# Preparing the node stage's weights and first rows inside the last round of the edge stage

### What does this kernel compute?

```python
h = concat([x[src], edge_attr], 1)             # 5000 x 640; x is first normed and relu'd (pre-LN)
h = relu(h @ W1 + b1) @ W2 + b2                # 5000 x 1280
agg = segment_mean(h, dst)                     # 10000 x 1280
z = concat([x, agg], 1)                        # x normed and relu'd here too
out0 = relu(z @ W3 + b3) @ W4 + b4             # W3 1792 x 640, W4 640 x 512
x1 = x + out0
```

### What does the change do?

The edge stage's loops on POOL, SP, ACT and DVE run over 4 rounds, and the fifth is written out (`round_(end, False)`). In it nothing is gathered, normed or transposed for a sixth round. Instead:

- SP, before the store of tile 3, loads W3's upper part and W4 (five DMAs) into the row buffer `X` and the attribute buffer `attr`, both free by then. Before the stores of tiles 4 and 5, once the low parts of W3 (W4) are made, it loads the first (second) 512 node rows into `X`.
- After the last block of the hidden layer ACT and DVE split W3 into the place of W1's parts, which nothing reads any more; after tile 4's rows they split W4 in the same way.
- DVE takes the statistics of the first 4 row tiles after tile 5 and of the other 4 after tile 6; ACT norms the first 4 after tile 6 and the other 4 after tile 7 and the last carry.

The node stage uses the same `X`, and W1's place for its weights; its own buffers for them are gone. It has no preamble of loads, statistics, norms and splits: PE transposes at once. DVE instead of POOL clears half of `XB`, and POOL no longer waits for weights and biases; ACT and DVE wait for the biases ahead of the loop. The numbering of rows and semaphores follows.

```diff
-def turn_plan(r, t):
+def node_weights(tile):
+    flat = tile[:, :, :].rearrange("p k n -> p (k n)")
+    return (flat[:, 0:KF * IN].rearrange("p (k n) -> p k n", k=KF),
+            flat[:, KF * IN:KF * IN + KI * F].rearrange("p (k n) -> p k n", k=KI))
+
+def turn_plan(r, t, end):
     during = ((0, 1), (2, 3), (4,), ())[t % GROUP]
+    if t >= GROUP and isinstance(r, int) and r == end:
+        during = ()
     return (r, 1, during) if t < GROUP else (r + 1, 0, during)
...
+        raw = [(X[:, b, :, :].rearrange("p j f -> p (j f)"), spare[:, b * F:(b + 1) * F]) for b in range(2)]
...
@@ edge stage, POOL
-                with pool.Fori(0, ER) as r:
+                with pool.Fori(0, end) as r:
@@ edge stage, SP, last round
+                for t in range(2 * GROUP):
+                    if t == 3:
+                        sp.wait_ge(tp_ready, ER * (2 * KI))
+                        load_weights(sp)
+                    if t in (4, 5):
+                        sp.wait_ge(w_lo, 2 * (t - 3))
+                        sp.dma_start(X[:, t - 4, :, :], group_rows(a["x"], t - 4, F)).then_inc(rows_loaded[t - 4], 16)
+                    store(end, t)
@@ edge stage, ACT
+                def weights_hi(q, hi):
+                    act.wait_ge(w_loaded[q], (48, 32)[q])
+                    act.copy(wide(hi)[:, HEAD], raw[q][0]).then_inc(w_hi, 1)
+                    act.copy(wide(hi)[:, TAIL], raw[q][1]).then_inc(w_hi, 1)
...
+                    if not following:
+                        act.wait_ge(hid_ready, ER * (2 * KH))
+                        weights_hi(0, W3h)
                     for t in range(4, 8):
                         edge_rows(r, t)
+                        if not following:
+                            if t == 4:
+                                weights_hi(1, W4h)
+                            elif t == 6:
+                                last_root(0)
+                                last_norm(0)
+                            elif t == 7:
+                                last_root(1)
                     carry_out(r, 7)
+                    if not following:
+                        last_norm(1)
@@ edge stage, DVE
+                    if not following:
+                        weights_lo(0, W3l, W3h)
                     for t in range(4, 8):
                         edge_rows(r, t)
+                        if not following:
+                            if t == 4:
+                                weights_lo(1, W4l, W4h)
+                            elif t == 5:
+                                last_stats(0)
+                            elif t == 6:
+                                last_scale(0)
+                                last_stats(1)
+                            else:
+                                last_scale(1)
                     sums(r, 7)
@@ node stage
-        X = sb("X", [P, 2, GROUP, F])
+        X = l0["X"]
-        W3h, W3l = sb("W3h", [P, KF, IN], F32R), sb("W3l", [P, KF, IN], F32R)
-        W4h, W4l = sb("W4h", [P, KI, F], F32R), sb("W4l", [P, KI, F], F32R)
+        W3h, W4h = node_weights(l0["W1h"])
+        W3l, W4l = node_weights(l0["W1l"])
@@ SP
-                for b in range(2):
-                    load(b, b)
-                sp.dma_start(W3raw, ...).then_inc(w3_loaded, 16)
-                sp.dma_start(W4raw, ...).then_inc(w_loaded, 16)
-                sp.wait_ge(init, 2)
+                sp.wait_ge(room, 1)
@@ POOL
-                pool.memset(XB[:, 1, :, :], 0.0).then_inc(init, 1)
-                pool.wait_ge(w_loaded, 48)
-                pool.wait_ge(init, 2)
+                pool.wait_ge(init, 1)
@@ ACT
-                root(0)
-                for i in range(GROUP):
-                    norm_rows(0, 2 * i)
-                split_on_act(act, W3raw, W3h[:, :, :], w3_loaded, 16, w_hi)
                 turned_rows(0, range(2 * KF))
-                split_on_act(act, W4raw, W4h[:, :, :], w_loaded, 48, w_hi)
+                act.wait_ge(w_loaded, 32)
@@ DVE
-                for i in range(GROUP):
-                    stats(0, 0, 2 * i)
-                mean(0)
-                scale(0)
-                split_on_dve(dve, W3raw, W3h[:, :, :], W3l[:, :, :], w_hi, 1, w_lo)
+                dve.memset(XB[:, 1, :, :], 0.0).then_inc(room, 1)
                 turned_rows(0, range(2 * KF))
-                split_on_dve(dve, W4raw, W4h[:, :, :], W4l[:, :, :], w_hi, 2, w_lo)
+                dve.wait_ge(w_loaded, 32)
@@ PE, turn_rows
-                        if c == 0:
-                            pe.wait_ge(h_ready, r * GT + (GROUP * b + GROUP))
+                        if c == 0 and not (isinstance(r, int) and r == 0):
+                            pe.wait_ge(h_ready, (r - 1) * GT + (GROUP * b + GROUP))
```

More of the change, by code:

```diff
@@ L504, in layer0_edges @@
     sum_stored = sem("b_stored")
+    rows_loaded = [sem("b_n0"), sem("b_n1")]
+    w_loaded = [sem("b_w3"), sem("b_w4")]
+    w_hi, w_lo = sem("b_whi"), sem("b_wlo")
+    n_step, n_var, n_std, n_norm, n_h = (sem("bn_" + n) for n in ("step", "var", "std", "norm", "h"))
     with ExitStack() as st:
@@ L547, in _, with store @@
                     sp.dma_start(attr[:, b, :, :], a["attr_win"][:, b, :, :]).then_inc(attr_loaded[b], 16)
-                with sp.Fori(0, ER) as r:
+                def store(r, t):
+                    sp.wait_ge(sum_scaled, (r * (2 * GROUP) + t) * 2 + 2)
+                    sp.dma_start(T0[bass.ds((r * (2 * GROUP) + t) * P, P), :], T[:, :]).then_inc(sum_stored, 16)
+                with sp.Fori(0, end) as r:
                     for t in range(2 * GROUP):
@@ L610, in _, with last_root, last_norm, round_ @@
                 transposed(0, 0, range(KI))
[L611 removed]
+                def weights_hi(q, hi):
+                    act.wait_ge(w_loaded[q], (48, 32)[q])
+                    act.copy(wide(hi)[:, HEAD], raw[q][0]).then_inc(w_hi, 1)
+                    act.copy(wide(hi)[:, TAIL], raw[q][1]).then_inc(w_hi, 1)
+                def last_root(b):
+                    n = slice(GROUP * b, GROUP * b + GROUP)
+                    act.wait_ge(n_var, GROUP * b + GROUP)
+                    act.activation(stt["std"][:, n], stt["mv"][:, n, 1], ACT.Sqrt, bias=keep["eps"][:, 0:1]).then_inc(n_std, 1)
+                def last_norm(b):
+                    act.wait_ge(n_norm, b + 1)
+                    for j in range(GROUP):
+                        relu_norm(act, X[:, b, j, :], X[:, b, j, :], stt, GROUP * b + j).then_inc(n_h, 1)
+                def round_(r, following):
                     for m in range(KH):
@@ L687, in _, with weights_lo, last_stats, last_scale @@
                 transposed(0, 0, range(KI))
-                with dve.Fori(0, ER) as r:
+                def weights_lo(q, lo, hi):
+                    for k, (rows, w) in enumerate(zip(raw[q], (HEAD, TAIL))):
+                        dve.wait_ge(w_hi, 2 * q + (k + 1))
+                        dve.tensor_tensor(wide(lo)[:, w], rows, wide(hi)[:, w].bitcast(F32), ALU.subtract).then_inc(w_lo, 1)
+                def last_stats(b):
+                    dve.wait_ge(rows_loaded[b], 16)
+                    for j in range(GROUP):
+                        dve.bn_stats(stt["raw"][:, GROUP * b + j, :], X[:, b, j, :]).then_inc(n_step, 1)
+                    dve.wait_ge(n_step, 5 * b + GROUP)
+                    for i in range(GROUP * b, GROUP * b + GROUP):
+                        dve.bn_aggr(stt["mv"][:, i, :], stt["raw"][:, i, :]).then_inc(n_var, 1)
+                def last_scale(b):
+                    n = slice(GROUP * b, GROUP * b + GROUP)
+                    dve.wait_ge(n_std, b + 1)
+                    dve.reciprocal(stt["rstd"][:, n], stt["std"][:, n]).then_inc(n_step, 1)
+                    dve.wait_ge(n_step, 5 * b + 5)
+                    dve.scalar_tensor_tensor(out=stt["shift"][:, n], in0=stt["mv"][:, n, 0], scalar=-1.0, in1=stt["rstd"][:, n],
+                                             op0=ALU.mult, op1=ALU.mult).then_inc(n_norm, 1)
+                def round_(r, following):
                     build_match(r, 0)
```

88 lines of the change are left out of this document (53 added, 35 removed).

### Where does the old version spend its time?

One profiled execution on the slowest core, in us unless ns is written; L12 is line 12 of the kernel. 1 busy time (PEld: TensorE's weight loads), 2 busy tenths in 40 slices (PEclk: granted clock), 3 DMA queues, 4 the chain that ended last, 5 costly groups with the idle time before them and its releaser, 6 DMA issues. The chain is left out here.

```text
span 2802.3 us, 39869 instructions
## 1 busy us (share of the span) xinstructions
PE 2391.5 (85%) x13547; PEld 2056.4 (73%) x13547; DVE 1564.4 (56%) x3050; ACT 1084.6 (39%) x1867; POOL 835.0 (30%) x694
## 2 busy tenths in 40 slices
PE   5979999999999599999999979965777357999466
PEld 5969898998889599999999868854322146777355
DVE  4643233232323466666666633376899656777554
ACT  2233333333433333333433346633566353333242
POOL 1001010100001211111111044435898345665566
PEclk9989999999999799999999979988888698999788
DMA  6101010101102423323323244414465484776444
GB/s 220 38 8 57 19 56 19 51 14 33 37 15 57 165 91 119 105 105 113 110 105 110 83 141 116 117 54 185 156 222 208 141 279 172 266 262 229 155 153 132
DMA packets 118780, 330.53 MB, mean 118 GB/s; under 512 B 25980, under 2 KB 39292, under 8 KB 100650
## 3 DMA queue, kind: packets, MB, share of 16 engines
q1 hardware_dynamic: 69200, 228.79, 22.6%
q0 software_dynamic: 42976, 99.29, 12.3%
q10 hardware_dynamic: 6530, 1.53, 0.3%
HBM read 247.97 MB, written 128.49 MB: 134 GB/s over the span
## 5 line engine op out<-in xcount | busy, mean ns | idle before, releaser
L136 PE MATMUL b_y_ps<-W23h,b_Rh 128*128 128x320 f32 x800 | 249.7, 312 | 0.0
L138 PE MATMUL b_y_ps<-W23h,b_Rl 128*128 128x320 f32 x800 | 246.3, 308 | 0.0
L137 PE MATMUL b_y_ps<-W23l,b_Rh 128*128 128x320 f32 x800 | 246.1, 308 | 0.0
L537 POOL DMA_INDIRECT b_X<-in_x,b_idx x40 | 40.3, 1008 | 630.1 <-PE b_tp_ps L717 619.5
L911 POOL DMA_INDIRECT c_G<-T,c_idx x80 | 84.2, 1053 | 455.2 <-DVE c_U L1012 432.9
L136 PE MATMUL b_hid_ps<-b_hTh,W1h 128*128 128x512 f32 x500 | 200.8, 402 | 7.9 <-ACT b_Rh L586 7.9
L136 PE MATMUL c_u_ps<-c_W3h,c_hTh 128*128 128x320 f32 x640 | 201.0, 314 | 0.0
L137 PE MATMUL b_hid_ps<-b_hTl,W1h 128*128 128x512 f32 x500 | 199.6, 399 | 0.0
L138 PE MATMUL b_hid_ps<-b_hTh,W1l 128*128 128x512 f32 x500 | 199.5, 399 | 0.0
L138 PE MATMUL c_u_ps<-c_W3h,c_hTl 128*128 128x320 f32 x640 | 197.9, 309 | 0.0
L137 PE MATMUL c_u_ps<-c_W3l,c_hTh 128*128 128x320 f32 x640 | 197.8, 309 | 0.0
(11 more groups left out here) (408 smaller groups left out, 6959.0 us busy)
## 6 DMA issues: line engine op xcount, KB each, us to landing
c_X<-in_x SPq DMA_DIRECT2D x21, 1024.0 KB, 5.2
x<-n_O SPq DMA_DIRECT2D x20, 1032.0 KB, 4.9
g_X<-x SPq DMA_DIRECT2D x20, 1032.0 KB, 6.9
x<-c_XB SPq DMA_DIRECT2D x20, 1028.0 KB, 3.9
n_X<-x SPq DMA_DIRECT2D x20, 1028.0 KB, 7.4
x<-g_O SPq DMA_DIRECT2D x20, 1024.0 KB, 3.9
c_XB<-in_x SPq DMA_DIRECT2D x19, 1024.0 KB, 5.4
out<-g_B SPq DMA_DIRECT2D x19, 1024.0 KB, 4.8
```

The lines of the kernel that those rows point to most:

```text
L136: pe.matmul(out, ah, bh, start=first, stop=False)
L137: pe.matmul(out, ah, bl, start=False, stop=False)
L138: return pe.matmul(out, al, bh, start=False, stop=last)
L537: pool.indirect_dma_start(X[:, i // GROUP, i % GROUP, :], None, a["x"][:, :], bass.IndirectOffsetOnAxis(idx[:, i:i + 1], 0), bounds_check= ...
```

### How long did it take before?

| what | value |
|---|---|
| time, median of 3 runs | 2812.04 us (2811.28 to 2815.32) |
| the profiled execution's own time | 2803.98 us |
| its span in the trace | 2802.3 us |
| mean granted clock of TensorE | 0.933 of full speed |
| PE busy | 2391.5 us (85% of the span) |
| DVE / ACT / POOL busy | 1564.4 / 1084.6 / 835.0 us |
| edge stage, about | 165 to 942 us of the span |
| node stage, about | 943 to 1620 us of the span |

### Did it help?

The edit saved 0.78% of the run time.

The median of 5 runs is 2791.70 us (2784.25 to 2795.1), beside 2812.79 (2811.28 to 2815.32) for 5 of the kernel before: ratio 0.9922, 95% interval 0.9906 to 0.9938, so 17.4 to 26.4 us less. The forecast was 2790.3.

What follows compares the result with a forecast made beforehand. PE, the busiest engine, was taken to be held up between the stages, 20.3 us for norms and 7.7 for DVE's taking out of transposes. Gains of 19.5 + 2.2 = 21.7 us from 2812.04 gave 2790.3 us, range 2783 to 2800.

Steps and rivals of the forecast that it cites:

- The start, 19.5: Node stage's start: without the preamble the first product comes 9.7 us in instead of 29.47; 19.5 us gained, clock loss included.
- The clock, 0.3: Node stage's start: the granted clock rises about when products begin; half-speed products cost 0.3 us, at most 1.3.
- (D): Rival, node stage: the clock does not come up, making it slower than before, 2822 us through a whole round; chance 0.03.
- The five chunks, 2.2: Last edge round: five chunks of transposes go from PE, 0.44 us each, 2.2 us gained.
- The moved work at 0: Last edge round: the added splits, statistics and norms on ACT and DVE hide behind PE's products, costing 0.
- (A): Rival, last edge round: a moved step costs PE or the barrier 1 to 6 us, 2791.3 to 2796.3 us; chance 0.13.
- The biases at 0: Node loop's start: biases land before ACT and DVE wait for them, costing 0; landing as late as before, 0.8 us.
- The gathers at 0: Node loop's start: the fourth gather lands 12.9 us into the stage, before DVE wants it, costing 0.
- (B): Rival, node loop's start: the third tile waits for gathers or biases, 0.5 to 3.5 us, 2791 to 2794 us; chance 0.10.
- The memset beside POOL's: Node stage's start: DVE's memset takes 1.74 us, is done before its first transpose is due and costs POOL nothing.
- (C): Rival, fourth edge round boundary: engines leaving their loops into new code cost 1 to 5 us, 2791.3 to 2795.3 us; chance 0.08.
- (E): Rival, seam or tail: less traffic or a shorter tail gains 1 to 4 us more, 2786.3 to 2789.3 us; chance 0.07.

Runs made afterwards that it cites:

- spare matmuls: The changed kernel with 14 unread matmuls ahead of the edge stage's last sum of runs and 18 behind it: 2795.82 us, 0.9949.
- the cut alone: The kernel before, its last edge round dropping the sixth round's gathers, norms and transposes, nothing moved in: 2809.48 us, 0.9991.
- its converse: The kernel before with 32 bytes of padding ahead of the node stage's weights: 2815.57 us, 1.0026.
- the rows moved alone: The changed kernel, but W3 and W4 loaded and split at the node stage's start, only rows handled in the last edge round: 2801.80 us, 0.9966.
- early sums: The changed kernel with PE's last sum of runs of a round issued one hidden block earlier: 2777.56 us, 0.9887; two further kernels add to it.
- late residuals: The changed kernel with SP's first residual loads, and round 1's rows behind them, held until the first four gathers landed: 2791.20 us, 0.9937.
- the weights moved alone: The changed kernel, but the 1024 rows loaded and normed at the node stage's start, only weights split in the last edge round: 2808.55 us, 0.9986.

### Why was the prediction right?

*The start, 19.5.* Right: the pairs came at s + 0.49, 2.98, 5.50 and 8.02 (forecast 0.5, 3.1, 5.6, 8.2), the first product at s + 9.64 (9.6 to 9.8). Reading the pace of the transposes off a seam of the same shape gave it to 0.1 us.

*The clock, 0.3.* Mis-sized in this trace: 1.1 us, near the bound of 1.3. The clock rose 11.7 us after PE's first transpose, where the edge stage's start had 8.6 and before's seam 6.2, so the reading "counted from the first product", s + 12.4, was the nearer one (s + 12.2). But this is chance: the same kernel run again rose at s + 9.1. Of the seven traces with this start and no spare matmuls, three rose at s + 12.1 to 12.3 and four at s + 9.1 to 9.8, where at most one or two products ran cold. Neither of the two readings holds for all, and what decides between them is not shown. By the letter of the signs named, a granted clock of 0.50 after s + 11 stood for (D); it was seen for 1.2 us, and the clock then came up, so (D) did not happen.

*The five chunks, 2.2.* Right: 2.2 on the product halves, 2.5 with the cut alone, 2.9 with the tail. The sign "the edge stage ends 2.2 us earlier" did not show in the trace, where s is 2.3 later: the later start and the two more falls hide it.

*The moved work at 0.* Right: (A) did not happen. ACT began W3 at 899.5, 4.9 us later than forecast, since after's whole edge stage ran later by 5.0 (start and falls). ACT had 0.83 and 0.32 us left, PE 1.9 us behind W4's split (1.8 forecast).

*The biases at 0.* Right; b4's issue took 0.52 us behind an empty queue instead of 3.60.

*The gathers at 0.* Wrong in its working. "[The fourth] lands 3.0 to 3.2 us later" failed: it landed 6.7 us after issue. The premise, "the old gathers ran while 2 MB of residual rows were in flight too, and those 3.2 us hold that", misread the trace of before. The row comes from the last four gathers alone, issued from 968.3 on (the landing of the others is not told), and the bulk loads were over by then: the DMA engines' share is 0.97 over 961 to 965 and 0.19 over 965 to 969. So 3.2 us was the price of a gather on quiet engines. What the prediction had at nothing was the load beside the gathers, that of round 1's rows above all: PE's earlier transposes free `X` earlier, and their load falls beside the fourth gather. Holding SP's loads back brings 3.2 back, so the loads are the cause. The forecast landing was s + 12.9, the measured first `add_run` s + 16.7, when PE already wants the buffer. In after's own trace PE did not wait; in 5 of the 7 traces with the change's seam and the residuals in their old place it did, by 1.4 to 2.6 us. The two without a wait are those whose clock rose only at s + 12. (B), given 0.10, thus holds more often than not; that it stayed out of the first trace was luck.

*The memset beside POOL's.* POOL's took 4.36 us against 4.37, and DVE's 1.77 (1.74 forecast). The Trainium skill's rule in "SBUF — State Buffer", "Who interferes with whom", is borne out for this pair. The prediction's other reading, that DVE's subtraction of W3 held a gather up, recurs in all four traces in which the two overlap (before, its converse, the cut alone, the rows moved alone): the gather takes 2.86 to 3.48 us instead of 1.0 and ends 0.9 us behind the subtraction. With the rows moved alone that subtraction runs from 955.71 to 958.54:

```profile
955.93 3.48 POOL L1014 DMA_INDIRECT c_G<-T,c_idx  x1 [0.30 <-issue]
```

DVE's first taking-out came at s + 2.24, not held back.

*Missed.* The weights' new place, 4.5 to 5 us more in the node loop. The diff showed it (the node weights became views into W1), and a row to compare by stood in the profile of before: its hidden matmuls of 512 columns, 399 ns, against 390 in W4's product.

*The sum.* With equal falls and an equal start the two traces differ by 12.3 + 3.4 + 1.8 = 17.5 us. These are 19.8 + 2.9 - 1.1 - 4.8 = 16.8 of the terms above, 0.7 less for what is unexplained in the node loop, and 1.4 in later stages, which is scatter: they took 1193 to 1199 us in the 14 traces. The two measurements of after say 21.1 (17.4 to 26.4) and 0.65% (0.50 to 0.81%), about 18. So 21.7 was within what can be measured but by the traces some 4 us too much; that the medians hit it to 1.4 us is luck, since the first comparison lay high. *From profile to median*, the 8.1 us: before's trace had an early edge stage (1.8) and two falls, where four are as frequent (3.2); 3.1 stay unexplained. (C), (D) and (E) did not show: the fourth boundary still waits 2.0 us, the clock was up at s + 12.2, and no further gain appeared.

What stays open: when an edge boundary's 2.0 us wait brings the clock down and when not, when it rises in the seam, and whether the reading of the operands' placement holds where it has not been seen.

### What carries over to other kernels?

Work moved into another stage's slack is priced well by the same work in a seam of the same shape; what such a forecast misses is what moves with it: the place of the operands in memory (32 bytes made 1.4% on a group of matmuls) and transfers that come to lie side by side, here a load that PE's earlier transposes set free 20 us sooner. When two preambles run in parallel, move both or gain little: 10.0 and 3.3 us alone, 19.8 together. And look at short waits that recur on the busiest engine before removing one long one: a reorder of three lines gave 13 us in the same stage.

### What did the runs show of the hardware?

- A matmul of 512 fp32r columns follows the last by 0.2273 or 0.2333 us at full clock, by where its operands lie. Shifting both weight parts by 32 bytes took 15 matmuls from 3.53 to 3.58 us and back. In all 14 traces the fast ones are those whose two operands start at the same remainder of 256 bytes, in the three products compared; no run was made to test this.
- After a wait of only 2.0 us of PE in a dense stretch the granted clock fell to 0.50 in 2 to 4 of 4 cases, at 1.6 us each. Where PE had no such wait (the three kernels with early sums) it fell at no boundary. The Trainium skill, "TensorE: Matmul & The Clock Gate", section "HAM oscillation — how this bites in real kernels", describes such falls behind idle gaps of PE that recur at every step, in its example waits of some 3 to 5 us for DMA. The traces agree that they recur, but here waits of 2.0 us were enough.
- An indirect gather lands after 3.0 to 3.2 us alone (late residuals), and beside 2 MB of rows on another queue after 3.3 to 5.0 us (the first three in after) or 6.7 (the fourth); with early sums the fourth took 8.1.
- A gather on POOL took 2.86 to 3.48 us instead of 1.0 in the four traces where it overlapped DVE's subtraction of W3 (128x2560, both inputs in SBUF), and ended 0.9 us behind it each time. Bulk loads are no rival cause: with the weights moved alone the DMA engines' share is 1.06 over 955 to 961 and the gathers take 1.0.
